# Pairwise field interaction on 8 cores: the work split by pairs in two batch passes, weights kept on chip, fields passing through 8 places

**Profiler page.** One profiled execution on the slowest core, in us unless ns is written; L12 is line 12 of the kernel. 1 busy time (PEld: TensorE's weight loads), 2 busy tenths in 40 slices (PEclk: granted clock), 3 DMA queues, 4 the chain that ended last, 5 costly groups with the idle time before them and its releaser, 6 DMA issues.

```text
span 192.0 us, 3193 instructions; the slowest of 8 cores (188.8 to 192.0 us)
## 1 busy us (share of the span) xinstructions
PE 181.8 (95%) x688; PEld 148.1 (77%) x688; DVE 129.8 (68%) x162; ACT 133.1 (69%) x210; POOL 96.6 (50%) x154
## 2 busy tenths in 40 slices
PE   6289999999999999999999999999999999999992
PEld 4068887668888888888888888888888888888782
DVE  1145359959697797839799874968577673575652
ACT  0444576699677798689586768787895772859453
POOL 0113134969938396473849556584748362320310
PEclk9999888898888888888888888888888888988888
DMA  4999999499999999999999999999467552464665
GB/s 86 175 318 281 326 365 410 144 319 280 352 270 332 355 351 282 299 299 352 335 320 261 377 326 346 356 349 316 158 253 228 214 218 109 174 265 177 264 240 201
DMA packets 16003, 53.20 MB, mean 277 GB/s; under 512 B 1904, under 2 KB 2160, under 8 KB 14576
## 3 DMA queue, kind: packets, MB, share of 16 engines
q1 hardware_dynamic: 15984, 52.99, 83.4%
HBM read 21.53 MB, written 31.46 MB: 276 GB/s over the span
## 4 chain that ended last, share of the span: by engine, by line
PE 79%; DMA 10%; SPq 4%; DVE 3%; issue 2%; ACT 0%; DVEq 0%; ACTq 0%
PE parts L593 43%; PE sums L569 29%; DMA seconds<-xt 10%; PE parts L569 3%; PE parts L585 2%; SPq L438 2%; DVE staged L984 1%; PE sums L585 1%; DVE t_raw L947 1%; SPq L480 1%; SPq L453 0%; SPq L492 0%; SPq L491 0%; SPq L463 0%; ACT staged L851 0%
## 5 line engine op out<-in xcount | busy, mean ns | idle before, releaser
L569 PE MATMUL sums<-x_split,w_plain 128*128 128x512 f32 x264 | 74.5, 428 | 0.4 <-DVE staged L984 0.2
L569 PEld LDWEIGHTS sums<-x_split,w_plain 128*128 128x128 f32 x264 | 56.5, 215 | 12.7 <-issue 1.2
L593 PE MATMUL parts<-t_split,w_strassen 128*128 128x512 f32 x180 | 54.6, 431 | 0.1
L773 ACT ACTIVATE staged<-staged,biases 128x1024 f32<-128x1024 f32 x28 | 32.3, 1154 | 20.1 <-DVE staged L984 20.1
L858 POOL TENSOR_TENSOR w_plain<-raw,w_plain 128x256 fp32r<-128x256 f32 x30 | 23.7, 791 | 43.1 <-ACT w_plain L710 43.1
L593 PEld LDWEIGHTS parts<-t_split,w_strassen 128*128 128x128 f32 x180 | 38.7, 216 | 8.5 <-issue 0.8
L988 DVE TENSOR_TENSOR staged<-parts,seconds 128x512 f32<-128x512 f32 x60 | 40.1, 687 | 2.6
L984 DVE TENSOR_TENSOR staged<-sums,seconds 128x1024 f32<-128x1024 f32 x22 | 26.9, 1224 | 21.1 <-PE sums L569 21.0
L593 PE MATMUL parts<-x_split,w_strassen 128*128 128x512 f32 x135 | 40.5, 431 | 0.1
L593 PEld LDWEIGHTS parts<-x_split,w_strassen 128*128 128x128 f32 x135 | 28.9, 215 | 6.7 <-issue 0.9
L892 POOL TENSOR_TENSOR w_strassen<-raw,w_strassen 128x384 fp32r<-128x384 f32 x15 | 18.9, 1259 | 28.2 <-ACT w_strassen L729 28.2
(11 more groups left out here) (39 smaller groups left out, 157.9 us busy)
## 6 DMA issues: line engine op xcount, KB each, us to landing
out<-staged SPq DMA_DIRECT2D x58, 512.0 KB, 10.3
seconds<-xt SPq DMA_DIRECT2D x9, 1024.0 KB, 13.5
raw<-wt SPq DMA_DIRECT2D x30, 256.0 KB, 10.7
firsts<-pt SPq DMA_DIRECT2D x2, 1024.0 KB, 11.7
seconds<-pt SPq DMA_DIRECT2D x4, 256.0 KB, 7.5
seconds<-xt SPq DMA_DIRECT2D x2, 512.0 KB, 9.5
out<-staged SPq DMA_DIRECT2D x3, 256.0 KB, 2.6
out<-staged SPq DMA_DIRECT2D x2, 128.0 KB, 2.1
```

Of the source, the lines that this page charges most:

```text
L569: mm = pe.matmul(bank, w_plain[:, w, m, PLAIN_BLOCK[m][c]], x_split[:, turn.row % 2, x, c, tile(t)], start=(c == 0 and w == HI and x == HI ...
L593: mm = pe.matmul(parts[:, bank], w_strassen[:, w, weights], samples(x), start=(opens and w == HI and x == HI), stop=(closes and w == LO), ...
L773: nc.scalar.activation(two_stages(half.h), two_stages(half.h), ACTF.Identity, bias=bias(half.unit, half.m)).then_inc(biased, 1)
```

**Old kernel.**

| what | value |
|---|---|
| time, median of 2 runs | 193.81 us |
| the profiled execution's own time | 193.6 us |
| its span on the slowest core (core 3) | 192.0 us |
| spans of the cores | 188.8 to 192.0 us |
| mean granted TensorE clock, cores 0 to 7 | 0.842 to 0.867 |
| TensorE matmul busy | 181.8 us, 95% of the span |
| ScalarE busy | 133.1 us, 69% |
| VectorE busy | 129.8 us, 68% |
| GpSimd busy | 96.6 us, 50% |
| memory read, written by one core | 21.53 MB, 31.46 MB |

**Computes.**

```python
row_idx, col_idx = np.triu_indices(16, k=1)
p = emb_inputs[:, row_idx]               # (2048, 120, 256)
q = emb_inputs[:, col_idx]
out = jnp.einsum('bpe,pef->bpf', p, weight) * q + bias   # weight (120, 256, 256), bias (120, 256)
```

**Patch.** Each core has 15 pairs for the whole batch, in two passes of 1024 samples, where it had 30 pairs for one half. A pair's weights are loaded once and stay on chip for the second pass; 6 buffers become 15. S3 and S4, two sums of weight blocks that were written over the raw weights, get a buffer of their own and are rounded apart from A12. A core knows its fields by 9 roles, which pass through 8 places on chip (there were 11 places for second fields and one for first fields), in each pass anew. The rows and turns are now listed: 8 rows, of which those with `(True, n)` hold Strassen pairs, 13 units in all, beside 17 plain ones. After the first loads, ScalarE's queue issues the loads of weights and fields, with waits for the place to be free, and SyncE's queue only the stores. The stages are 28, the matmuls of the warm-up 11, and the first unit's tiles are taken in another order.

```diff
 CORES = 8
-BATCH_PARTS = 2
-PAIR_PARTS = CORES // BATCH_PARTS
+PASSES = 2
...
-COLS = BATCH // BATCH_PARTS
+COLS = BATCH // PASSES
...
-OWN_PAIRS = PAIRS // PAIR_PARTS
...
-STAGES = 22
-RAWS = 6
-WARMERS = 7
+OWN_PAIRS = PAIRS // CORES
...
+STAGES = 28
+WARMERS = 11
...
-ROW_SLOTS = (
-    (0, 1, 2, 3),
-    (0, 1, 2, 3, 4, 5),
-    (0, 1, 2, 3, 6, 7, 8, 9, 10),
-    (7, 0, 8, 1, 9, 2, 10, 3),
-    (8, 9),
-    (2,),
+CORE_FIELDS = (
+    (8, 3, 11, 13, 14, 15, 11, 10, 12),
+    (3, 2, 1, 8, 9, 7, 15, 6, 5),
...
+ROLES = 9
+
+
+PLAIN_TURN = (False, 2)
+ROW_PLANS = (
+    (0, 1, (3, 8, 6, 4, 7), (PLAIN_TURN, PLAIN_TURN, (True, 1), (True, 1))),
+    (0, 0, (3, 8, 4, 6, 7, 5), ((True, 1), (True, 1), (True, 1), (True, 1))),
+    (0, 3, (4,), (PLAIN_TURN,)),
+    (0, 2, (3, 8, 4), (PLAIN_TURN, PLAIN_TURN, PLAIN_TURN)),
+    (1, 1, (3, 8, 4, 6, 7), ((True, 1), (True, 1), (True, 2))),
+    (1, 0, (3, 8, 4, 6, 7, 5), ((True, 1), (True, 1), (True, 1), (True, 1))),
+    (1, 2, (3, 8, 4), (PLAIN_TURN, PLAIN_TURN, PLAIN_TURN)),
+    (1, 3, (4,), (PLAIN_TURN,)),
 )
-SLOT_FIELDS = (
-    [14, 13, 15, 12, 10, 11, 3, 4, 7, 6, 5],
-    [12, 14, 15, 13, 11, 9, 1, 5, 6, 7, 4],
-    [8, 11, 10, 9, 3, 2, 5, 12, 14, 13, 15],
-    [10, 8, 11, 9, 2, 3, 7, 13, 15, 14, 12],
+ROWS = len(ROW_PLANS)
+PASS_OF = tuple(plan[0] for plan in ROW_PLANS)
+SOURCE_OF = tuple(plan[1] for plan in ROW_PLANS)
+
+
+PAIR_ORDER = []
+for _pass, _source, _seconds, _ in ROW_PLANS[:ROWS // 2]:
+    PAIR_ORDER += [(_source, _second) for _second in _seconds]
+
+
+FIELD_LOADS = (
+    (0, 3, 1, None), (0, 8, 2, None), (0, 0, 3, None), (0, 4, 4, None), (0, 6, 5, None),
+    (0, 7, 6, 1), (0, 5, 0, 4), (0, 2, 3, 5), (1, 1, 7, 6),
+    (1, 3, 6, 8), (1, 8, 5, 8), (1, 0, 3, 9), (1, 4, 0, 9), (1, 6, 1, 10), (1, 7, 2, 11),
+    (1, 5, 4, 13), (1, 2, 7, 15),
 )
...
+PLACES = 8
+LEAD_WEIGHTS = 4
...
+def all_loads():
+
+
+    source = (PASS_OF[0], SOURCE_OF[0])
+    place, evicted, landings, loads = {source: 0}, {}, {source: 0}, {}
+    holder, count = {0: source}, [0] * PLACES
+    for part, role, n, turn in FIELD_LOADS:
+        load = (part, role)
+        if n in holder:
+            evicted[load] = holder[n]
+        holder[n], place[load] = load, n
+        count[n] += 1
+        landings[load] = count[n]
+        loads.setdefault(turn, []).append(load)
+    return place, evicted, landings, loads
+
+
+PLACE, EVICTED, LANDINGS, LOADS = all_loads()
+HEAD_LOADS = LOADS.pop(None)
+WEIGHTS_UNTIL = [sum(u.first_turn <= turn.n + LEAD_WEIGHTS for u in WEIGHTS) for turn in TURNS]
...
-        firsts = sbuf("firsts", [P, FIRST_PLACES, CHUNKS, COLS], F32)
-        seconds = sbuf("seconds", [P, SLOTS, CHUNKS, COLS], F32)
+        fields = sbuf("fields", [P, PLACES, CHUNKS, COLS], F32)
         x_split = sbuf("x_split", [P, 2, 2, CHUNKS, COLS], F32R)
...
-        raw = sbuf("raw", [P, RAWS, 4, P], F32)
+        raw = sbuf("raw", [P, OWN_PAIRS, 4, P], F32)
         s_raw = sbuf("s_raw", [P, 2, P], F32)
+        s34_raw = sbuf("s34_raw", [P, 2, 2, P], F32)
...
+
+        def out_of(u, m):
...
         @block.sync
         def _(sp):
-            def load_weights(q):
-                u = WEIGHTS[q]
-                sp.dma_start(raw_of(u), wt[:, u.pair]).then_inc(raw_landed[q % RAWS], 16)
...
-            load_weights(0)
             load_row_0(0, 1)
             load_row_0(1, 0)
             load_row_0(1, 1)
-            f = FIRST_LOADS[0]
-            sp.dma_start(seconds[:, f, 0], x_cols[:, f, 0]).then_inc(second_landed, 16)
-            load_weights(1)
-            sp.dma_start(seconds[:, f, 1], x_cols[:, f, 1]).then_inc(landed[f], 16)
+            part, role = HEAD_LOADS[0]
+            sp.dma_start(field(part, role)[:, 0], x_cols[:, part, role, 0]).then_inc(second_landed, 16)
+            sp.dma_start(field(part, role)[:, 1], x_cols[:, part, role, 1]).then_inc(landed[PLACE[part, role]], 16)
             sp.dma_start(biases[:], bt).then_inc(bias_landed, 16)
-            load_weights(2)
-            load_second(FIRST_LOADS[1])
-            load_first(1)
-            load_weights(3)
-            load_second(FIRST_LOADS[2])
-            load_second(FIRST_LOADS[3])
-            load_weights(4)
-            load_weights(5)
-            load_behind_plain(PLAIN[0])
+            for n, load in enumerate(HEAD_LOADS[1:]):
+                load_weights(2 + n)
+                load_field(load)
             for turn in TURNS:
...
 
         @block.tensor
         def _(pe):
-            def first_products(bank):
-
-                parts_ready = ((0, HI, HI, (w_hi_ready, first_hi_ready)), (1, HI, HI, (x_hi_ready,)),
-                               (0, LO, HI, (w_lo_ready,)), (0, HI, LO, (first_lo_ready,)),
-                               (1, LO, HI, ()), (1, HI, LO, (x_lo_ready,)))
-                for k, (c, w, x, ready) in enumerate(parts_ready):
+            def first_unit():
+
+                m0, m1 = TURNS[0].halves
+                banks = [[parts[:, TILES * m0.banks + t] for t in range(TILES)],
+                         [sums[:, tile(t)] for t in range(TILES)]]
+                order = ((0, HI, HI, (w_hi_ready, first_hi_ready)), (1, HI, HI, (x_hi_ready,)),
+                         (0, LO, HI, (w_lo_ready,)), (0, HI, LO, (first_lo_ready,)),
+                         (1, LO, HI, ()), (1, HI, LO, (x_lo_ready,)))
+                for k, (c, w, x, ready) in enumerate(order):
                     for part in ready:
                         pe.wait_ge(part, 1)
-                    pe.matmul(bank, w_plain[:, w, 0, PLAIN_BLOCK[0][c]], x_split[:, 0, x, c, tile(0)],
-                              start=k == 0, stop=k == len(parts_ready) - 1)
+                    pe.matmul(banks[0][0], w_plain[:, w, 0, PLAIN_BLOCK[0][c]], x_split[:, 0, x, c, tile(0)],
+                              start=k == 0, stop=k == len(order) - 1)
+                for half, t in ((m1, 0), (m0, 1), (m1, 1)):
+                    if half is m1:
+                        pe.wait_ge(w_lo_ready, 2)
+                    for c in range(CHUNKS):
+                        pe.wait_ge(first_lo_ready if c == 0 else x_lo_ready, t + 1)
+                        for w, x in PRODUCTS:
+                            mm = pe.matmul(banks[half.m][t], w_plain[:, w, half.m, PLAIN_BLOCK[half.m][c]],
+                                           x_split[:, 0, x, c, tile(t)],
+                                           start=(c == 0 and w == HI and x == HI), stop=(c == CHUNKS - 1 and w == LO))
+                    if t == TILES - 1:
+                        mm.then_inc(plain_done, 1)
 
             def plain(turn, half, t):
...
+                pe.wait_ge(s34_lo_ready, b.n + 1)
                 wait_t(b, T3)
...
@@ -659,13 +623,18 @@
                 a, b = turn.a, turn.b
                 if b:
                     product_7(b)
-                if turn is TURNS[-1]:
+                if turn is TURNS[0]:
+                    first_unit()
+                elif turn is TURNS[-1]:
                     last_plain(turn)
                 elif a is None:
+                    if b and splits_next(turn):
+                        product_3(b)
                     plain(turn, turn.halves[0], 0)
                     plain(turn, turn.halves[0], 1)
                     if b:
-                        product_3(b)
...
@@ -722,11 +691,16 @@
                 nc.scalar.copy(w_strassen[:, HI, W_S1:W_S2 + 1], s_raw[:]).then_inc(s12_hi_ready, 1)
 
             def round_a12(s):
+                if s.n > 0:
+                    act.wait_ge(p2_done, s.n)
+                nc.scalar.copy(w_strassen[:, HI, W_A12], raw_of(s)[:, A12]).then_inc(a12_hi_ready, 1)
+
+            def round_s34(s):
 
                 act.wait_ge(s_summed, 4 * s.n + 4)
                 if s.n > 0:
                     act.wait_ge(p3_done, s.n)
-                nc.scalar.copy(w_strassen[:, HI, W_A12:W_S4 + 1], raw_of(s)[:, A12:A11 + 1]).then_inc(a12_hi_ready, 1)
...
+            def wait_place(load):
+
+                old = EVICTED.get(load)
+                if old is None:
+                    return
+                for row in range(ROWS):
+                    if (PASS_OF[row], SOURCE_OF[row]) == old:
+                        act.wait_ge(x_lo_ready, TILES * (row + 1))
+                        if row in TROWS:
+                            for k in range(4):
+                                act.wait_ge(t_summed[k], TROWS.index(row) + 1)
+                plains = [u.n for u in PLAIN if (PASS_OF[u.row], u.j) == old]
+                if plains:
+                    act.wait_ge(multiplied, CHUNKS * (max(plains) + 1))
+                strassens = [u.n for u in STRASSEN if (PASS_OF[u.row], u.j) == old]
+                if strassens:
+                    act.wait_ge(s_multiplied, 4 * (max(strassens) + 1))
+
+            def load_field(load):
+                part, role = load
+                wait_place(load)
+                act.dma_start(field(part, role), x_cols[:, part, role]).then_inc(landed[PLACE[load]], 16)
+
```

(92 more changed lines are left out.)

142 lines of the change are left out of this document (72 added, 70 removed), and 6 rows, old and new, of the table CORE_FIELDS.

**Effect.** Change in run time: +4.5%.

| what | before | after |
|---|---|---|
| time, median | 194.64 us (10 runs) | 202.78 us (11 runs, 201.69 to 203.74) |
| ratio to before, 95% interval | | 1.0447 (1.0389 to 1.0505) |
| span of the slowest core in the profile | 192.0 us | 201.0 us |
| TensorE busy, matmuls | 181.8 us, 688 | 185.4 us, 698 |
| ScalarE busy | 133.1 us, 69% | 134.3 us, 67% |

The account below looks back on a forecast made before the run. The prediction took TensorE to bound the kernel, without gaps from about 12 us on: 193.8 + 1.5 (more matmuls) - 1.5 (head saving) + 1.0 (matmuls held up by ScalarE) = 194.8 us, range 191.5 to 199.5.

Parts of the forecast that it names:

- Six more matmuls, 1.5 us on the path: Whole kernel: new row plans need 681 matmuls against 675, six more at 0.256 us, adding 1.5 us on TensorE.
- 1.5 us saved in the head: Head: about 1 us less waiting for first weights and fields, some 0.5 us from four more warmers quickening matmuls.
- Transfers near to neutral: Whole kernel: loads rise from 21.5 to about 22.8 MB, stores stay the same, 28 stages give slack; no time added.
- ScalarE too full, 1 us: At 40 to 60 us: load issues and separate rounding raise ScalarE's share from 0.83 to about 0.95; 1 us allowed.
- The strongest other way: Second turn: ScalarE waits for the next row's late field, TensorE loses 5 us or more, 199 us; slower by over 2% 0.22.

**Why the prediction was wrong.**

The prediction was 194.8 us, with 191.5 to 199.5 as its range and 0.22 for slower by over 2%. Measured were 202.78 us, 8.1 us over before by the medians, and 4.5% (3.9 to 5.1) by the ratio. The step that failed is the one that took the transfers as near to neutral and allowed 1 us for matmuls held up: in their place stood 21 matmuls lost in the first 50 us (5.4 us, the forecast saving of 1.5 us gone with them) and about 7 at 150 us (1.8 us).

**The main cause.** TensorE falls behind in the first 50 us, by 21 matmuls of about 0.256 us, 5.4 us on the profiled core (17 to 34 matmuls on the eight). It idles: from 20 to 50 us it was busy 23.5 to 25.6 of 30 us on the eight cores, before 28.3 to 29.8, at a clock that was not lower. Two things of the change do it together. Strassen pairs begin at 25 us, after two plain turns, where the kernel before had four and began them at 36 us; their steps on ScalarE and VectorE stand behind the preparation of the second row, which can't simply be put off (one turn later, TensorE was at 119 to 130 matmuls at 50 us, the worst head of all), and TensorE waits 1.5 us at 28 us and 2.4 us at 33 us. And the last two of the first fields land at 30.7 to 33.8 and 35.9 to 38.5 us, 4 to 5 us later than need be, since a field and weights issued later on ScalarE's ring share the transfer engines with them. With that later field put in line behind them, they landed at 26.9 to 28.8 and 31.4 to 33.9 us and about 7 matmuls came back, but the two waits stayed. On chips that granted nearly the full clock, the head as it is in the change had 128 to 136 matmuls at 50 us; with the first row in five plain turns it had 130 to 148, since TensorE then waited 6.9 us for a field that landed at 33.6 us; with the fields landing early because the loads of the turns were moved to SyncE's queue it had 139 to 150. With the plain turns and the later field in line, and the third fault below mended, it had 161 to 165, and the ratio to before was 1.024.

**Six more matmuls, 1.5 us on the path:** right. The counts are 687 and 681 without the warm-up, and the rate in the dense stretches is unchanged.

**1.5 us saved in the head:** wrong. On the profiled core the wait for the weights went from 3.3 to 2.3 us, most of which the longer warm-up took (the first real matmul started at 8.26 us instead of 8.53), and the one for the field from 0.9 to 0.2 us. The first unit was done at 16.0 us instead of 17.3, which is near the forecast. But VectorE's four new sums for the first row stood ahead of the first multiplication, TensorE waited 1.8 us for it, and the second unit began at 17.9 us instead of 17.3. The other cores have hardly any of that wait and no saving either: over the eight the second unit began at 16.1 to 17.9 us, before at 15.0 to 17.7.

**Transfers near to neutral:** this step failed. The bytes were right, 22.82 MB read where about 22.8 were forecast. But the prediction weighed totals where it should have followed single landings against the turn that needs each. The total is not what cost the time; that the last field of the head landed at 38 us, where in the kernel before it landed at about 31, is a part of it. The same oversight hid the third fault: in the second pass one field is issued in the turn in which it is rounded and lands 9.1 us later. ScalarE waits 2.6 us for it and TensorE 1.4 us. With that load issued three turns earlier, beside the later field in line, each core did 40 matmuls from 140 to 150 us instead of 33 on the profiled one, and it made the kernel 2.1 us faster (202.60 to 200.51 us).

**ScalarE too full, 1 us:** this failed too; the size was too small and the mechanism was another. From 40 to 60 us ScalarE was busy 17.45 of 20 us, and with four load issues of 0.34 us, which the profile doesn't count as busy, this is the forecast share of 0.95 or nearly. But TensorE ran without a gap from 46 us. What costs the time in the head is not how full ScalarE is but its order: a short copy behind a wait for a field, a rounding of 2.0 us and two biases of 1.15 us. With the turn loads moved off ScalarE nothing was won in the whole; the kernel took 201.76 us or more on a chip where before takes 182.08, as loads behind the stores then came late.

**The strongest other way**, ScalarE waiting in the second turn for the next row's field and 5 us lost, to 199 us: it named the place. ScalarE did wait there, 0.8 us on the profiled core and up to 2.0 us on others. The time went beyond its 199 us, as it held one of three faults.

What stays open: how the 5.4 us divide between the order of the steps and the landings, since neither repair alone shows its worth; and how much the clock gives back: the later field in line won 7 matmuls by 50 us but only 0.3 us in the end, and from 50 to 100 us the cores then did 190 matmuls where those of the change, run again on that chip, did 206 at a higher clock. Multiplying by a field long landed, so that only VectorE's wait for the last one went, gave 0.9 us, within the noise. On the chips with nearly the full clock the change itself was not run.

**What to carry to other kernels.**

When loads are moved to a second ring, write down for each early transfer when it lands and which step needs it; equal totals say nothing, and a later load on another ring can overtake earlier ones. Before a pipeline of dependent steps on other engines is started earlier, check that what stands in front of its short steps in each queue can be done by then, and that a load and its use don't share a turn. Where a head has two such faults, mending one may not show in the time, as here.

**What the runs showed of the hardware.**

The same kernel before took 194.6 us at first and 195.0 us on a second occasion, but 182.1 and 182.2 us on two other chips. The first ones granted 0.81 in dense stretches (78 matmuls in 20 us); on the other two its mean was 0.96 to 1.00, and variants of the changed kernel did 90 in 20 us there at 1.00, the level of 2.4 GHz. The page "TensorE: Matmul & The Clock Gate" of the Trainium skill (Part 1, on the peak-current limiter) has 13/16 of the full clock when three or more cores of a die run dense matmuls: 0.81 agrees where the kernel took 195 us, but on the two other chips the eight cores ran it at 0.96 to 1.00, and there the measurement decides.

On one chip the kernel after the change was granted 1.00 on six cores to 100 us in one execution, with 0.3 to 2.3 us of gaps from 40 to 60 us. Three variants with next to no gap in that stretch (the later field in line; the same with the late field of the second pass loaded earlier; the first Strassen pair multiplied by a field that had landed) were granted 0.81 to 0.84 there and 0.81 to 100 us. So filling gaps may pay less than their length, though no run here shows that the gaps are the reason: when the change was first measured, four cores with gaps of 0.5 to 1.5 us from 40 to 60 us were granted 0.81 from 60 to 140 us.
